# A four-layer graph network on one core: aggregation in three split passes, shorter factor steps, another order of the filter's parts

## The diff under test

From the fifth batch on (`PLAIN = 4`), ScalarE and VectorE split `adj` and `xk` of batch t+2 into high and low parts in iteration t (`adj_high`, `xk_high` and two subtractions), and the aggregation is done in three fp32r passes. `adj` is loaded one iteration sooner for this. The parts take two more of the slots' space, so ten batches instead of eight are loaded again in layer 2: four before its preparation, two after, and four one by one in its first rounds. The factor steps read copies kept in PSUM (`skb`, `nq`) and some are computed in another form, in 15 instructions instead of 12. The filter starts with part 2, the odd phase, and its low part is made first. Some PSUM banks change places. The three iterations at each end are now written out rather than two in all, and the loop holds ten.

```diff
             ATp = pair("AT", [P, C, N])
+            msgp = pair("msg", [P, C, D])
+            xkp = pair("xk", [P, C, D])
             with ExitStack() as last_tmp:
-                msgp = [last_tmp.enter_context(nc.sbuf_tensor(f"msg_{n}", [P, C, D], F32R)) for n in ("hi", "lo")]
+                adjp = [last_tmp.enter_context(nc.sbuf_tensor(f"adj_{n}", [P, C, N], F32R)) for n in ("hi", "lo")]
             values = tmp.enter_context(nc.sbuf_tensor("values", [P, B * C * 4 * 5 + P], F32R))
-        WSLOTS = 8
+        WSLOTS = 10
         EARLY = 4
+        FRONT = EARLY + 2
+        PLAIN = 4
...
-        nq = sb("nq", [P, C])
...
+        skb = bank[3][:, 400:400 + C * 3].rearrange("p (c d) -> p c d", d=3)
+        nq = bank[3][:, 400 + C * 3:400 + C * 4]
...
-        DIST = [1, 6, 7, 2]
+        DIST = [3, 6, 7, 2]
...
-        S_STEPS = 12
+        S_STEPS = 15
 
         def iterations(eng, iteration):
 
-            iteration(0, 0, True, False)
-            with eng.Fori(0, (B - 2) // 2) as i:
-                iteration(i * 2 + 1, 1, False, False)
-                iteration(i * 2 + 2, 0, False, False)
-            iteration(B - 1, 1, False, True)
+            for t in range(PLAIN - 1):
+                iteration(t, t % 2, t == 0, False)
+            with eng.Fori(0, (B - PLAIN - 2) // 2) as i:
+                iteration(i * 2 + PLAIN - 1, 1, False, False)
+                iteration(i * 2 + PLAIN, 0, False, False)
+            for t in range(B - 3, B):
+                iteration(t, t % 2, False, t == B - 1)
+
+        def splits_ahead(t):
+            return not (isinstance(t, int) and not PLAIN <= t + 2 < B)
...
-            slot = B - 3 if first else B - 2
+            slot = WSLOTS if first else B - 2
...
-                    (C - 1, C, bank[1][:, 0:D + 3].rearrange("p (c k) -> p c k", k=D + 3)))
+                    (C - 1, C, bank[7][:, 0:D + 3].rearrange("p (c k) -> p c k", k=D + 3)))
...
-                if not first:
-                    if not last:
-                        sp.wait_ge(s_adj, 16 * t)
-                        load_adj(t + 1)
+                if isinstance(t, int) and 1 <= t < PLAIN - 1:
+                    sp.wait_ge(s_adj, 16 * t)
+                    load_adj(t + 1)
+                if splits_ahead(t):
+                    sp.wait_ge(s_adj, 16 * (t + 1))
+                    load_adj(t + 2)
+                if not first:
                     store_x2(t - 1)
                     store_wh(t - 1)
...
-            with sp.Fori(EARLY, WSLOTS) as i:
+            with sp.Fori(EARLY, FRONT) as i:
...
-            with sp.Fori(0, (B - 4) // 2) as i:
+            for t in range(WSLOTS - FRONT):
+                third(t, t % 2, 2)
+                sp.dma_start(adj[:, FRONT + t], adj_t[FRONT + t].rearrange("(c p) i -> p c i", p=P)).then_inc(s_adj4, 16)
+            with sp.Fori((WSLOTS - FRONT) // 2, (B - 4) // 2) as i:
...
-                pool.tensor_tensor(c1d[:, 1, 0:L - 1], later, odd[:, 0:L - 1], ALU.subtract).then_inc(s_c1l, 1)
-                for k, (whole, n) in enumerate(((c1d[:, 0, :], L), (c1d[:, 1, :], L - 1), (odd, L))):
-                    pool.wait_ge(s_c1T, 4 * b + k + 2)
+                for i, (k, whole, n) in enumerate(((2, odd, L), (0, c1d[:, 0, :], L), (1, c1d[:, 1, :], L - 1))):
+                    pool.wait_ge(s_c1T, 4 * b + i + 2)
                     pool.tensor_tensor(c1p[1][:, k, 0:n], whole[:, 0:n], c1p[0][:, k, 0:n].bitcast(F32),
                                        ALU.subtract).then_inc(s_c1l, 1)
+                    if k == 2:
+                        pool.tensor_tensor(c1d[:, 1, 0:L - 1], later, odd[:, 0:L - 1],
+                                           ALU.subtract).then_inc(s_c1l, 1)
...
+                if splits_ahead(t):
+                    pool.wait_ge(s_xkl, t + 3 - PLAIN)
+                if not last:
                     x1_low(t + 1, 1 - p)
...
+            def adj_high(b):
+                act.wait_ge(s_agg, b)
+                act.wait_ge(s_adj, 16 * b)
+                for c in range(C):
+                    act.copy(adjp[0][:, c, :], adj[:, adj_slot(b), c, :]).then_inc(s_adh, 1)
+
+            def xk_high(b):
+                act.wait_ge(s_x, 16 * (b + 1))
+                act.copy(xkp[0][:], xk[:]).then_inc(s_xkh, 1)
...
-                for k in range(2):
-                    act.wait_ge(s_c1l, 5 * t + k + 1)
-                    act.copy(c1p[0][:, k, 0:L - k], c1d[:, k, 0:L - k]).then_inc(s_c1T, 1)
                 act.wait_ge(s_c1T, 4 * t + 1)
                 act.copy(c1p[0][:, 2, :], c1_phases()[1]).then_inc(s_c1T, 1)
+                for k in range(2):
+                    act.wait_ge(s_c1l, 5 * t + 2 * k + 1)
+                    act.copy(c1p[0][:, k, 0:L - k], c1d[:, k, 0:L - k]).then_inc(s_c1T, 1)
...
                     x2_t(t - 1)
+                if splits_ahead(t):
+                    adj_high(t + 2)
                 act.wait_ge(s_cvx, 2 * (t + 1))
...
                 act.copy(xnp_[0][:], bank[2][:]).then_inc(s_xn, 1)
+                if splits_ahead(t):
+                    xk_high(t + 2)
                 if not last:
...
-                    st.did(dve.tensor_tensor(sk[:, c0_:c1], src[:, :, D:], bse[:].rearrange("p (a d) -> p a d", a=1)
-                                             .broadcast_to((P, c1 - c0_, 3)), ALU.add))
+                    shift = bse[:].rearrange("p (a d) -> p a d", a=1).broadcast_to((P, c1 - c0_, 3))
+                    for dst in (skb[:, c0_:c1], sk[:, c0_:c1]):
+                        st.did(dve.tensor_tensor(dst, src[:, :, D:], shift, ALU.add))
                 st.wait()
-                st.did(dve.tensor_copy(both(0, 6)[:, :, :, 0:3], twice(sk[:])))
-                st.did(dve.tensor_tensor(sq[:], sk[:], sk[:], ALU.mult))
-                st.did(dve.tensor_scalar(both(32, 3), twice(sk[:]), 2.0, None, ALU.mult))
+                st.did(dve.tensor_copy(both(0, 6)[:, :, :, 0:3], twice(skb)))
+                st.did(dve.tensor_tensor(sq[:], skb, sk[:], ALU.mult))
+                st.did(dve.tensor_scalar(both(32, 3), twice(skb), 2.0, None, ALU.mult))
                 st.wait()
-                st.did(dve.tensor_tensor(both(0, 6)[:, :, :, 3:6], twice(sk[:]),
-                                         twice(F[:, :, 0:3].bitcast(F32)), ALU.subtract))
-                st.did(dve.tensor_reduce(nq[:], sq[:], AX.X, ALU.add, negate=True))
+                st.did(dve.tensor_reduce(nq, sq[:], AX.X, ALU.add, negate=True))
+                st.did(dve.tensor_tensor(both(0, 6)[:, :, :, 3:6], twice(skb), twice(F[:, :, 0:3].bitcast(F32)),
+                                         ALU.subtract))
+                for at in (38, 41):
+                    st.did(dve.scalar_tensor_tensor(out=F[:, :, at:at + 3], in0=skb, scalar=2.0,
+                                                    in1=F[:, :, 32:35].bitcast(F32),
+                                                    op0=ALU.mult, op1=ALU.subtract))
                 st.wait()
-                st.did(dve.tensor_scalar(both(38, 3), twice(F[:, :, 3:6].bitcast(F32)), 2.0, None, ALU.mult))
                 for at in (12, 46):
-                    st.did(dve.tensor_copy(F[:, :, at], nq[:]))
+                    st.did(dve.tensor_copy(F[:, :, at], nq))
                 st.wait()
                 for at in (13, 47):
-                    st.did(dve.tensor_tensor(F[:, :, at], nq[:], F[:, :, 12].bitcast(F32), ALU.subtract))
+                    st.did(dve.tensor_tensor(F[:, :, at], nq, F[:, :, 12].bitcast(F32), ALU.subtract))
                 st.end()
...
                 dve.tensor_tensor(xnp_[1][:], bank[2][:], xnp_[0][:].bitcast(F32), ALU.subtract).then_inc(s_xnl, 1)
+                if splits_ahead(t):
+                    dve.wait_ge(s_adh, C * (t + 3 - PLAIN))
+                    dve.tensor_tensor(adjp[1][:], adj[:, adj_slot(t + 2)], adjp[0][:].bitcast(F32),
+                                      ALU.subtract).then_inc(s_adl, 1)
+                    dve.wait_ge(s_xkh, t + 2 - PLAIN + 1)
+                    dve.tensor_tensor(xkp[1][:], xk[:], xkp[0][:].bitcast(F32), ALU.subtract).then_inc(s_xkl, 1)
...
                 pe.wait_ge(s_x, 16 * (b + 1))
+                if not (isinstance(b, int) and b < PLAIN):
+                    pe.wait_ge(s_xkl, b - PLAIN + 1)
+                    pe.wait_ge(s_adl, b - PLAIN + 1)
+                    for c in range(C):
+                        ins = mm3(bank[4][:], [x[:, c, :] for x in xkp], [a[:, c, :] for a in adjp], c == 0, c == C - 1)
+                    ins.then_inc(s_agg, 1)
+                    return
...
                 pe.wait_ge(s_x1T, 2 * (t + 1))
+                if not first:
+                    pe.wait_ge(s_gh, t)
...
-                    pe.wait_ge(s_c1l, 5 * t + part + 3)
+                    pe.wait_ge(s_c1l, 5 * t + (4, 5, 2)[part])
...
-                conv(0, 0, 4)
+                    pe.wait_ge(s_half, 5)
+                conv(2, 0, 4)
                 pe.wait_ge(s_F, S_STEPS * (t + 1))
                 for c in range(C):
```

(32 more changed lines are left out.)

## What the kernel has to compute

```python
# layer 0, for each batch b: adj (16, 512, 512), x (16, 512, 128)
aggregated = einsum('bnm,bmd->bnd', adj, x)
h = relu(((1 + eps) * x + aggregated) @ W1 + b1)
x = layernorm(x + h @ W2 + b2)
# layer 1
h = relu(bn1(conv1d(x, conv1)));  h = bn2(conv1d(h, conv2, 17 taps))
x_conv = relu(h + x)
s = x @ w_se.T + b_se                       # three features per node
dist = sq[:, None] + sq[None, :] - 2 s s^T  # sq = sum(s * s)
x_nmp = (exp(-dist) * adj) @ relu(x @ w_msg.T + b_msg)
x = layernorm(x + gru([x_conv, x_nmp], x))
# layer 2: attention with statistics over all batches; layer 3: attention with adj as mask
```

## Baseline

| | |
|---|---|
| time, median of 3 | 802.09 us (801.89 to 803.7) |
| profiled execution, its time and span | 804.15 us, 802.3 us |
| TensorE busy | 777.2 us (97%), granted clock 0.991 of full |
| VectorE busy | 627.7 us (78%) |
| ScalarE busy | 460.8 us (57%) |
| GpSimd busy | 415.5 us (52%) |
| 40 to 500 us: TensorE, VectorE, ScalarE, GpSimd busy | 457.15, 346.15, 221.24, 204.26 of 460 us; DMA share 0.19 |
| 530 to 600 us: TensorE busy, DMA share | 65.9 of 70 us; 0.50 |
| TensorE's waits in 40 to 520 us | 1.6 us once on VectorE's `ghT`, 1.2 us once on GpSimd's `c_lo`, 0.3 us once on `AT_lo` |

### Its profile

One profiled execution on the slowest core, in us unless ns is written; L12 is line 12 of the kernel. 1 busy time (PEld: TensorE's weight loads), 2 busy tenths in 40 slices (PEclk: granted clock), 3 DMA queues, 4 the chain that ended last, 5 costly groups with the idle time before them and its releaser, 6 DMA issues. The chain is left out here.

```text
span 802.3 us, 15569 instructions
## 1 busy us (share of the span) xinstructions
PE 777.2 (97%) x4611; PEld 622.4 (78%) x4611; DVE 627.7 (78%) x1861; ACT 460.8 (57%) x908; POOL 415.5 (52%) x503
## 2 busy tenths in 40 slices
PE   9899999999999999999999998989899999999995
PEld 7779889888888788798788787877667667766662
DVE  5768768769768768768768776598899999678995
ACT  2354454454454544444454454348899997488883
POOL 1454445345336335345344343361877777169995
PEclk9999999999999999999999998999999999999998
DMA  8021131130220230330330300053533334234422
GB/s 286 4 78 56 53 105 38 66 105 26 78 105 13 92 105 10 94 105 0 105 102 3 105 26 1 27 186 135 206 106 113 94 108 140 91 112 134 142 80 66
DMA packets 50865, 70.19 MB, mean 87 GB/s; under 512 B 3792, under 2 KB 22032, under 8 KB 50704
## 3 DMA queue, kind: packets, MB, share of 16 engines
q1 hardware_dynamic: 50400, 69.65, 26.6%
q10 hardware_dynamic: 432, 0.15, 0.1%
HBM read 52.98 MB, written 16.81 MB: 87 GB/s over the span
## 5 line engine op out<-in xcount | busy, mean ns | idle before, releaser
L1754 PE MATMUL bank<-c_hi,conv_hi 128*128 128x256 f32 x416 | 124.2, 299 | 1.2 <-POOL c_lo L745 1.2
L1755 PE MATMUL bank<-c_lo,conv_hi 128*128 128x256 f32 x416 | 118.2, 284 | 0.0
L1756 PE MATMUL bank<-c_hi,conv_lo 128*128 128x256 f32 x416 | 118.0, 284 | 0.0
L751 POOL TENSOR_TENSOR AT_lo<-AT,AT_hi 128x512 fp32r<-128x512 f32 x64 | 82.1, 1304 | 67.7 <-ACT AT_hi L945 67.7
L1754 PEld LDWEIGHTS bank<-c_hi,conv_hi 128*128 128x128 f32 x416 | 79.8, 192 | 8.3 <-issue 7.7
L1755 PEld LDWEIGHTS bank<-c_lo,conv_hi 128*128 128x128 f32 x416 | 79.8, 192 | 0.7
L1756 PEld LDWEIGHTS bank<-c_hi,conv_lo 128*128 128x128 f32 x416 | 79.7, 192 | 0.0
L1387 DVE SCALAR_TENSOR_TENSOR nT<-trT,ghT 128x512 f32<-128x512 f32 x16 | 11.1, 693 | 71.2 <-ACT trT L1000 71.2
L866 POOL TENSOR_SCALAR zT<-AT,c,d 128x512 f32<-128x512 f32 x62 | 55.0, 892 | 21.0 <-PE bank L2019 10.7
L734 POOL TENSOR_TENSOR x_lo<-x1T,x_hi 128x512 fp32r<-128x512 f32 x16 | 21.4, 1338 | 79.2 <-ACT x1T L941 79.2
L1750 PE MATMUL bank<-adj,xk 128*128 (+1 forms) x128 | 57.8, 593 | 0.4 <-DMA adj<-adj_t 0.4
(11 more groups left out here) (390 smaller groups left out, 2313.7 us busy)
## 6 DMA issues: line engine op xcount, KB each, us to landing
adj<-adj_t SPq DMA_DIRECT2D x23, 1024.0 KB, 7.0
xk<-x_tok SPq DMA_DIRECT2D x16, 256.0 KB, 2.8
xT<-x_fm SPq DMA_DIRECT2D x16, 256.0 KB, 3.0
x_dram<-c1w SPq DMA_DIRECT2D x16, 256.0 KB, 2.0
wh_dram<-whk SPq DMA_DIRECT2D x16, 256.0 KB, 2.1
ebc<-ei_dram SPq DMA_DIRECT2D x16, 256.0 KB, 3.4
hp_dram<-nT SPq DMA_DIRECT2D x16, 256.0 KB, 2.0
whk<-wh_dram SPq DMA_DIRECT2D x15, 256.0 KB, 2.6
```

The costliest lines, as they stand in the source:

```text
L751: pool.tensor_tensor(ATp[1][:, c, :], AT[:, c, :], ATp[0][:, c, :].bitcast(F32), ALU.subtract).then_inc(s_al, 1)
L1754: pe.matmul(out_, w[0], x[0], start=start, stop=False)
L1755: pe.matmul(out_, w[0], x[1], start=False, stop=False)
L1756: return pe.matmul(out_, w[1], x[0], start=False, stop=stop)
```

## Timing with the edit

New time over old: 0.9873, so faster.

The changed kernel takes 792.87 us (median of five, 790.65 to 793.84) against 803.7 us (801.89 to 804.28) for the kernel before on the same chip. The ratio is 0.9873, with a 95% interval of 0.9856 to 0.9889: 1.3% faster, about 10.2 us. The profiled execution has a span of 790.9 us, 11.4 us less than the 802.3 us before.

What follows compares the result with a forecast made beforehand. TensorE was taken to set the time, busy 457 of 460 us from 40 to 500 us. Sum: 802.1 - 10.1 (aggregation) + 1.5 (factor chain) = 793.5 us, range 789.5 to 798.5.

Steps and rivals of the forecast that it cites:

- what the shorter aggregation spares TensorE: Aggregation on TensorE: twelve passes take 2.75 us instead of 3.59, sparing 0.84 us a batch, 10.1 us in 12 batches.
- The new work: ScalarE's copies and VectorE's subtractions, 3.4 us, fit idle times of 2.72 and 4.51 us, with 0.3 and 1.1 us to spare.
- The case feared most: VectorE's 2048-wide subtraction takes 6.6 us, not 2.7; gate chain 2.3 us late in 12 batches, about 820 us; slower 0.06.
- The factor chain: VectorE's steps before the factor transposes must shorten as TensorE comes 0.84 us sooner; charged up to 0.15 us a batch, 1.5 us.
- The filter's order: Start of the filter: odd phase first takes one GpSimd step off, paying for TensorE's earlier arrival there; no separate time given.
- The reloads: Spread reloads bring 2 MB more where DMA engines are half idle; put at zero, 1 us either way.

## Looking back

### Why the prediction was right

The forecast was 793.5 us (789.5 to 798.5); it is 792.87 us, 1.3% under the kernel before. The mechanism was right. That the number came within 0.6 us is partly luck: the forecast took 8.6 us off 802.1 us, and measured are about 10.2 us off a kernel before that took 802.9 to 803.7 us in the later executions. The gain is no effect of the clock: in the executions with a mean granted clock of 0.995, the kernel before took 802.68 to 803.30 us and the changed one 792.67 and 792.87 us.

**The main cause is TensorE's shorter aggregation.** With the aggregation alone put back to full matmuls and everything else changed, the kernel took 800.71 us, 7.8 us more. TensorE is busy nearly without a gap in the iterations, and from the start of an aggregation to the next work it now takes 2.76 us (twelve passes 0.23 us apart) instead of 3.43 us. Over twelve batches that is 8.0 us. The forecast put this term, what the shorter aggregation spares TensorE, at 10.1 us: it set the duration of a row, 3.59 us, which overlaps the next instruction by 0.16 us, against distances between starts. That term was mis-sized by 2.1 us. The Trainium skill, FP8 and Floating Point Precision, section TensorE Precision Notes, says that true FP32 goes four times through the array. The trace comes out near it: 3.43 us for four matmuls is 0.86 us each, 3.7 of the 0.23 us passes, so that three passes take 80% of the time and not 75%.

**The new work does fit into idle time.** The forecast put the copies into ScalarE's idle time ahead of its read of `trT`, and the subtractions into VectorE's idle time ahead of the gate arithmetic, and they did fit there. VectorE's subtraction of `adj` takes 2.28 us (2.7 were allowed), ScalarE's four copies 2.18 us (2.4 allowed), and the kernel that did all this and still aggregated in full matmuls was 0.3% faster than the kernel before, not slower. The case feared most, that the subtraction runs at the 1.66 us per 512 columns that another one took beside GpSimd, did not come about. GpSimd is idle at that time, in part because the change holds it back until VectorE is done; no run took that hold away, so what it is worth is not shown. The forecast's price for that case, a gate chain 2.3 us too late, does not follow from its terms: 6.6 + 0.7 us of subtraction less 4.51 us of idle time are 2.8 us.

**The factor chain had to become shorter, and did by more than was allowed for.** The factors are short VectorE steps that must be done before TensorE transposes them. The forecast charged up to 0.15 us a batch, 1.5 us in all (12 x 0.15 would be 1.8), for TensorE arriving earlier than they do. Measured is no wait: the chain takes 1.73 us instead of 3.6 us and ends 1.27 us early. With the old factor steps alone put back the kernel took 803.17 us: TensorE waited for `F_` in each of twelve iterations, 6.8 us in all, and the gain was gone. The largest part of why it shortened can be read from the rows: a write of 24 elements takes 0.60 to 0.75 us when it reads SBUF while GpSimd subtracts, and 0.17 us when it reads PSUM while GpSimd subtracts. The steps also changed their form, and no run parted the two. The Trainium skill, SBUF — State Buffer, section Who interferes with whom, describes a port pair which VectorE and GpSimd share and which, when VectorE works in a two-port mode, the one that issues first holds for its whole instruction. The trace before the change agrees: the 0.60 us step begins at 272.26, GpSimd's subtraction at 272.19, and they end at 272.86 and 272.82.

**The filter's order paid for the earlier arrival there.** The forecast said that starting the 17-tap filter with its odd phase, which needs one GpSimd step less, makes up for TensorE coming sooner, and it did. With the old order alone put back the kernel took 798.81 us; the filter then began 0.44 us later in each of twelve iterations.

**The reloads were put at zero, 1 us either way, and cost 1.5 us**, in rounds two to five of layer 2, where two more batches of `adj` are loaded again than before and four of the ten reloads stand among the rounds. Half idle DMA engines on average were the wrong thing to look at; the loads of 256 KB (`ebc`), most of them issued right behind a reload of 1 MB, landed in the median after 5.7 us in that stretch, and after 3.3 us in the same rounds of the kernel before. ScalarE waited 1.57 us for one of them, and never there before; that this wait is the 1.5 us is argued from its size and place, and no run parts the two added reloads from their new places. With all reloads issued ahead of the rounds the kernel took 799.81 us, and ScalarE waited 7.2 us at once for `ebc`.

**The last iteration was not in the forecast.** It is 3.2 us shorter in the profiled executions. Of that about 0.6 us is a shorter wait for the filter's first part; most of the rest goes with the granted clock, which was 0.50 for 6.8 us before and stayed at 1.00 after. These are two single executions, and the one before took 804.15 us, above the median of its kernel, so the typical gain there may be smaller than 3.2 us. The forecast's errors cancelled: 2.1 us too much from the passes, against 1.5 us charged for factors that cost nothing, 1.1 us that the other two parts give over twelve iterations (0.1 us each), and the last iteration; the reloads took 1.5 us the other way.

### What to carry to other kernels

- Price a group of matmuls by the distance from its first start to the next instruction's start, not by the duration of its row, when the alternative is priced by distances.
- When the busiest engine is made shorter, every chain that ended just in time becomes the limit. Look for the ones with no slack at the new arrival time: here two, and leaving either one out gave back 6 to 10 of the 10 us.
- Small VectorE steps beside GpSimd's subtractions can become shorter when their operands are kept in PSUM: here 0.60 or 0.75 us became 0.17 us.

### What was not expected of the hardware

- One VectorE subtraction over 2048 columns took 2.28 us, where four of 512 columns would take 4 x 0.68 = 2.72 us.
- The granted clock in the last iteration fell in some profiled executions and not in others: to 0.50 for 6.8 us in the kernel before, for 3.4 us with the aggregation in full matmuls and with the old factor steps, and not at all in the changed kernel, with the old filter order (idle times of 1.5 and 1.2 us, against 1.6 and 1.2 us before the change) or with the reloads ahead. The idle time ahead of it does not sort them: in the kernel with full matmuls it was 1.5 and 0.6 us, as in the changed kernel, and the clock fell in one and not in the other. Nor is it a property of the kernel alone: the mean granted clock of the kernel before ran from 0.988 to 0.996 in 20 further executions, and that of the changed kernel from 0.993 to 0.997 in five. The cause stays open. Its price can be read between two kernels with nearly the same waits: 34.1 us for this iteration with 6.8 us at the lower level, 31.5 us without, 2.7 us.
